# An attention kernel with relative positions: the exponential of the first key half goes to a PSUM bank instead of SBUF

## What was changed

The exponential of half 0 is written to `ps_y` in PSUM, ScalarE's cast and VectorE's subtraction read it there, and half 1 stays in `p32`. There is one such bank and not two, so the exponential of half 0 of unit n now waits for the low part of unit n-1 instead of n-2.

```diff
-                wait(act, lo0_ready, n - 1)
-                heads_last(k, 0).then_inc(exp0_ready, 1)
+                wait(act, lo0_ready, n)
+                heads_last(ps_y[:, :], k, 0).then_inc(exp0_ready, 1)
                 act.wait_ge(shifted, n + 1)
 
                 wait(act, lo1_ready, n - 1)
-                heads_last(k, 1).then_inc(exp_ready, 1)
-
-            def heads_last(k, kh):
-                return nc.scalar.activation(p32[:, k % 2, kh, :].rearrange("p (g q h) -> p g q h", g=G, h=HH),
+                heads_last(p32[:, k % 2, 1, :], k, 1).then_inc(exp_ready, 1)
+
+            def heads_last(dst, k, kh):
+                return nc.scalar.activation(dst.rearrange("p (g q h) -> p g q h", g=G, h=HH),
...
-                nc.scalar.activation(probs[:, k // 8, 0, kh, k % 8, :], p32[:, k % 2, kh, :],
+                nc.scalar.activation(probs[:, k // 8, 0, kh, k % 8, :], (ps_y[:, :], p32[:, k % 2, 1, :])[kh],
                                      ACT.Copy).then_inc((hi0_ready, hi_ready)[kh], 1)
...
-                nc.vector.tensor_tensor(probs[:, k // 8, 1, 0, k % 8, :], p32[:, k % 2, 0, :],
+                nc.vector.tensor_tensor(probs[:, k // 8, 1, 0, k % 8, :], ps_y[:, :],
                                         probs[:, k // 8, 0, 0, k % 8, :], ALU.subtract).then_inc(lo0_ready, 1)
```

More of the change, by code:

```diff
@@ L774, in build_main @@
     identb, negid = v["identb"], v["negid"]
-    ps_s, ps_o, ps_r = v["ps_s"], v["ps_o"], v["ps_r"]
+    ps_s, ps_o, ps_r, ps_y = v["ps_s"], v["ps_o"], v["ps_r"], v["ps_y"]
     ps_tb = v["ps_t"][:, 0:COLS // 2].bitcast(BF16).rearrange("p (g n) -> p g n", g=G)
```

## The program it belongs to

```python
content = jnp.einsum('bhqd,bhkd->bhqk', q, k)
relative = jnp.einsum('bhqd,qkd->bhqk', q, rpk)
scores = (content + relative) / jnp.sqrt(jnp.float32(hd))
w = jax.nn.softmax(scores, axis=-1)
out = jnp.einsum('bhqk,bhkd->bhqd', w, v) + jnp.einsum('bhqk,qkd->bhqd', w, rpv)
return out.reshape(B, S, D) @ Wo.T + bo
```

## Baseline

| | |
|---|---|
| time, median of 3 | 490.93 us (490.7 to 492.62) |
| the profiled execution | 489.48 us, span 487.7 us, mean granted TensorE clock 0.979 |
| busy, share of the span | PE 86%, DVE 88%, ACT 87%, POOL 70% |
| busy in the 300 us from 150 to 450 us | PE 281.94, DVE 289.93, ACT 291.31, POOL 236.97 us |
| idle of ACT in that stretch, with releaser | 5.4 us ahead of the exponentials, 3.3 us ahead of the copy of half 0 |

### One profiled run, no edit

How to read it: one execution, slowest core, us unless ns; L and a number is a source line. 1 busy time by engine, 2 the same in 40 slices (tenths; PEclk the granted TensorE clock), 3 DMA queues, 4 the chain that set the end, 5 groups by cost and what they waited for, 6 DMA issues and landing times.

```text
span 487.7 us, 24893 instructions
## 1 busy us (share of the span) xinstructions
PE 417.8 (86%) x10258; PEld 335.7 (69%) x10258; DVE 428.3 (88%) x881; ACT 423.4 (87%) x806; POOL 339.0 (70%) x370
## 2 busy tenths in 40 slices
PE   0788888679999999999999999999999999999733
PEld 0345545667878778777778777877877777877622
DVE  8888755489999999999999999999999999999534
ACT  2889998299999999999999999999999999999400
POOL 6558767347576687979687978779797968785400
PEclk9999999899999999999999999999999999999966
DMA  7634735941215242424345142425242434513595
GB/s 162 217 70 123 121 68 146 188 104 43 56 36 91 45 82 52 77 55 72 77 72 92 42 68 66 86 45 83 53 75 64 62 65 86 88 43 62 111 256 131
DMA packets 159464, 43.09 MB, mean 88 GB/s; under 512 B 122256, under 2 KB 156536, under 8 KB 159224
## 3 DMA queue, kind: packets, MB, share of 16 engines
q1 hardware_dynamic: 154352, 40.45, 40.7%
q10 hardware_dynamic: 5000, 1.05, 1.2%
HBM read 21.55 MB, written 16.79 MB: 79 GB/s over the span
## 4 chain that ended last, share of the span: by engine, by line
issue 23%; DVE 21%; PE 20%; ACT 15%; DMA 1%; SPq 1%; DVEq 0%; ACTq 0%
DVE mx L1225 10%; ACT big L1188 7%; DVE mcol L1266 6%; PE ps_t L1101 5%; PE ps_s L1019 4%; PE ps_s L1014 3%; ACT xr L1153 3%; PE ps_o L1036 3%; PE ps_s L1116 3%; ACT s L1146 3%; ACT p L1168 2%; DVE big L1229 2%; DMA xr<-rel_dram 1%; PE ps_s L1091 1%; DVE attT L1247 1%
## 5 line engine op out<-in xcount | busy, mean ns | idle before, releaser
L860 POOL TENSOR_TENSOR big<-p,big 128x512 f16<-128x512 f32 x128 | 148.9, 1163 | 89.3 <-ACT big L1188 89.3
L1188 ACT ACTIVATE big<-p 128x512 f16<-128x512 f32 x256 | 164.3, 643 | 0.0
L1168 ACT ACTIVATE p<-ps_s 128x512 f32<-128x512 f32 x256 | 139.5, 601 | 9.5 <-PE ps_s L1116 3.8
L1229 DVE TENSOR_TENSOR big<-p,big 128x512 f16<-128x512 f32 x128 | 113.5, 887 | 9.6 <-ACT big L1188 7.1
L276 POOL COPY by_q_room<-qrel 96x256 uint32<-96x256 uint32 x128 | 104.9, 835 | 3.1 <-POOLq L300 3.1
L1019 PE MATMUL ps_s<-by_q_room,e 96*128 96x64 f16 x2048 | 103.1, 192 | 0.0
L1014 PE MATMUL ps_s<-qbd,kst 96*128 96x128 f16 x1024 | 99.4, 219 | 2.8 <-PEq L300 2.5
L1266 DVE TENSOR_REDUCE mcol<-ps_t 128x4 bf16<-128x512 bf16 x128 | 87.4, 683 | 5.1 <-PE ps_t L1101 4.5
L1225 DVE TENSOR_TENSOR mx<-s,ps_s 128x512 bf16<-128x512 bf16 x128 | 86.6, 676 | 3.2 <-ACT s L1146 2.1
L1146 ACT ACTIVATE s<-ps_s 128x512 bf16<-128x512 f32 x128 | 77.8, 608 | 9.7 <-PE ps_s L1019 6.9
L1019 PEld LDWEIGHTS ps_s<-by_q_room,e 96*128 96x128 f16 x2048 | 85.4, 97 | 0.0
(11 more groups left out here) (108 smaller groups left out, 456.2 us busy)
## 6 DMA issues: line engine op xcount, KB each, us to landing
rel_dram<-xr SPq DMA_DIRECT2D x32, 256.0 KB, 3.2
xr<-rel_dram SPq DMA_DIRECT2D x64, 128.0 KB, 3.7
kst<-big SPq DMA_DIRECT2D x48, 64.0 KB, 2.0
qrel<-qr_dram SPq DMA_DIRECT2D x192, 16.0 KB
qbd<-q_dram SPq DMA_DIRECT2D x192, 16.0 KB
y_dram<-big SPq DMA_DIRECT2D x4, 512.0 KB, 3.2
big<-y_dram SPq DMA_DIRECT2D x4, 512.0 KB, 5.3
out<-big SPq DMA_DIRECT2D x8, 256.0 KB, 3.4
```

The source lines that it names most:

```text
L860: nc.gpsimd.tensor_tensor(probs[:, k // 8, 1, 1, k % 8, :], p32[:, k % 2, 1, :], probs[:, k // 8, 0, 1, k % 8, :], ALU.subtract).then_inc( ...
L1168: return nc.scalar.activation(p32[:, k % 2, kh, :].rearrange("p (g q h) -> p g q h", g=G, h=HH), ps_s[:, k % 2, kh, :].rearrange("p (g h q ...
L1188: nc.scalar.activation(probs[:, k // 8, 0, kh, k % 8, :], p32[:, k % 2, kh, :], ACT.Copy).then_inc((hi0_ready, hi_ready)[kh], 1)
L1229: nc.vector.tensor_tensor(probs[:, k // 8, 1, 0, k % 8, :], p32[:, k % 2, 0, :], probs[:, k // 8, 0, 0, k % 8, :], ALU.subtract).then_inc( ...
```

## A guess before measuring

VectorE was taken to close the loop at 2.82 us a unit, with ACT and PE near saturation. Of 0.21 us saved a unit 0.1 us was counted, 12.8 us in all: 490.9 - 12.8 = 478 us, range 469 to 489 us.

## On the chip

The edit saved 2.6% of the run time.

The changed kernel took 478.09 us in the median of 4 executions (477.34 to 478.54), the kernel before on the same chip 491.05 us (490.7 to 492.62). The ratio is 0.9736, with a 95% interval of 0.9716 to 0.9755: 2.6% faster, some 13 us. The profiled execution took 478.54 us with a span of 476.7 us.

A forecast was written before the change was run, and what follows sets the result against it.

The forecast's parts named there:

- The low part would fall: VectorE's low part of half 0 falls from 887 to about 680 ns, giving VectorE 0.21 us a unit, 26 us over 128 units.
- the loop that sets the unit: VectorE's cycle of maximum, transposes, column maximum, low part, next maximum; a unit takes 2.82 us, the low part counting in full.
- 0.10 us of the 0.21 us a unit: Share of VectorE's saving expected to reach the unit's time, 12.8 us in all.
- the next limits: ACT and PE, with some 9 and 18 us idle in 300 us, stop the gain near 2.68 to 2.75 us a unit.
- ScalarE's cast from PSUM: ScalarE's cast costs what its copy of the scores costs, 608 ns against 643: 35 ns a unit, 4 us.
- The exponential's tighter wait: Exponential of half 0 waits for the low part of the unit just before; mostly met once the low part is shorter.
- the way to the slower side: Exponentials, cast, low part and every fourth unit's move form one loop: 2.90 us a unit, 501 us; chance of slower 0.10.
- GpSimd's copies may shorten: GpSimd's copies may take less time too, off the path that sets the time; no size given.

## Afterwards

### Why the prediction was right

The main cause of the measured gain, stated outright: VectorE's low part of half 0 (f32 minus high part) had two operands in SBUF and was held up whenever a GpSimd instruction had started ahead of it and was still running; with one operand in PSUM it is not. The number that shows it: with that one operand moved and nothing else, the kernel took 477.89 us against 490.88 us before, as fast as the full change (478.09 us).

- The low part would fall from 887 to about 680 ns, because its shortest runs took 672 ns and because the equally large maximum, with one operand in PSUM, took 676 ns beside a busy GpSimd. Right: 687 ns. For the maximum this was read from a mean alone; the trace bears it out, with 672 to 689 ns for all 128 of them. Beside no GpSimd instruction it had taken 0.685 us before, beside a GpSimd addition 1.075 us; now it takes 0.68 to 0.69 us beside any. The Trainium skill, SBUF — State Buffer, section Who interferes with whom, states the mechanism: a VectorE instruction with two SBUF inputs contends with a GpSimd instruction that reads SBUF, and one with at most one SBUF input, outside the two-port modes, does not. The traces agree, with 1.08 us before and 0.68 us after beside the same 0.87 us addition.
- The low part lies on the loop that sets the unit, in full. That it lies there is right: shortening it alone gave the whole gain, and TensorE's idle time ahead of its transposes, which wait for the maximum behind the low part, fell from 14.9 to 7.9 us. "In full" is not shown, as only a part of the saving could come through. That part was put at 0.10 us of the 0.21 us a unit, since PE and ACT stood close behind. Measured: 0.11 us (2.82 to 2.71 us), of 0.20 us. The predicted time, 478 us, was met by 478.09 us. To hit it this closely was luck: the 0.10 us was a choice out of the 0.07 to 0.14 us that the next limits left open, which would give 482 to 473 us.
- The next limits stand near 2.68 to 2.75 us a unit. Right in size, but the idle times of 9 us (ACT) and 18 us (PE) in 300 us, from which they were read, give 2.74 and 2.65 us. A busy time per unit is also no hard floor: with VectorE's operand moved and ScalarE left alone the unit took 2.72 us, under ScalarE's 2.74 us, and ScalarE was busy only 2.70 us of it, although its instructions were no shorter one by one; they overlapped more. The prediction left open which engine it would be. It is TensorE: with 8 of its 24 value products left out of each unit the changed kernel took 469.36 us, and with half of ScalarE's cast of half 1 left out it took 477.51 us (476.19 to 478.78), the same as before that cut.
- ScalarE's cast from PSUM would save 35 ns a unit, 4 us. This term was mis-sized. The cast fell by 29 ns (643 to 614), but the two instructions behind it rose by 19 and 18 ns, and the sum of the five means of a unit stayed (3,096 ns before, 3,095 after). With the cast alone moved, ScalarE's busy time fell by 0.02 us a unit (2.74 to 2.72 us). The kernel then took 489.37 us, ratio 0.9971 (0.9953 to 0.9989), 1.5 us less; on top of the VectorE part it adds nothing that can be seen. The time was not off by it, since the sum was capped by the next limit and not built from this term.
- The exponential's tighter wait would be mostly met with the shorter low part. Right: the view of waits of the changed kernel shows none of ScalarE in its steady state, and with VectorE's operand alone moved and the old wait kept the kernel was no faster (477.89 us). With the long low part the tighter wait alone cost 2.3 us (493.14 us, ratio 1.005, 2.85 us a unit). So the way to the slower side that was named is real but smaller than its 2.90 us a unit, and it is the short low part that makes the wait vanish.
- GpSimd's copies may shorten, off the path. They did, 835 to 629 ns. In the trace before no wait for these copies is seen between 150 and 440 us, which speaks for their being off the path; no run shortened them alone, as they came with the low part's change every time.

### What to carry to other kernels

A VectorE instruction with two SBUF operands and a wide spread of durations (here 672 to 1178 ns for one shape) is worth sorting by what GpSimd does meanwhile. An operand that ScalarE writes anyway can go to a free PSUM bank; here VectorE's instruction fell from 887 to 687 ns and GpSimd's copies from 835 to 629 ns. Size the gain as the step down to the next engine's time per unit, and not as the time saved on the instruction: of 0.20 us a unit 0.11 us came through here. A single buffer in place of two is affordable if its reader is short: the same wait cost 0.5% with the long reader and nothing visible with the short one.

### What the runs showed of the hardware that was not expected

- The one that starts second is held, whichever engine it is on. Before, all 75 low parts that overlapped GpSimd had started behind a GpSimd instruction; they took 0.69 to 1.18 us and ended 0.55 to 0.64 us after it. The 50 copies that started while a low part was under way took 1.11 us, the others 0.63 us. The start of the held instruction is not lost: a low part that started 0.53 us before the end of a GpSimd addition ended 0.55 us after that end, although it takes 0.69 us when alone.
- A ScalarE cast that reads PSUM instead of SBUF lasts 29 ns less, and the instructions recorded behind it last 19 and 18 ns more, while ScalarE's busy time falls by 0.02 us a unit. Durations of overlapping ScalarE instructions are not to be added up; the union of their times is what counts.
- In the changed kernel the exponential of half 0 lasts 593 ns into PSUM and that of half 1 600 ns into SBUF. Half 0 against itself, from 150 to 440 us: 604 ns into SBUF before, 595 ns into PSUM after. The Trainium skill, ScalarE: Activation LUTs, section Step-by-step: what each stage is for, says that ScalarE writes faster to PSUM than to SBUF; the traces agree, by 7 to 9 ns at 512 columns, too little to be seen in the time.
